# Weight parts, row copies and the unit table at other times between w_down and the units

## The edit

The last seven weight parts are filled at m = 7, 8, 12, 13, 14, 15, 20 instead of 13, 15, 19, 21, 23, 25, 27, and the eleven early ones are asked for one at a time, the second one pair of tiles later. GpSimd makes its empty rows after the last pair of w_down instead of the eighth. `row_j` gets a second buffer, and the row tails (weights and destination) are written for each half of a batch by itself. The second half of the rows is turned at stages 2, 7, 11, 18 (7 was 6). The unit table is cut into four pieces at m = 18 to 21 (all of it was at m = 17). `hf`, the shared expert's gelu output, moves to another part of `tmp`, ScalarE and VectorE no longer wait for the x2 transposes ahead of the stages, and TensorE waits for the last three x2 sums at m = 1 instead of m = 0. In the pairs, x2_high comes after the first tanh of a pair and x2_low one slot later. The base rows of the output are all stored after the loads of the weight parts, four superchunks before the units' first loads and four after them.

```diff
@@ -39,6 +39,8 @@
 LAG = 3
 STAGES = 4 * SUPERS
 BATCH_AT = (0, 4, 9, 16)
+SECOND_AT = (2, 7, 11, 18)
+TABLE_AT = (18, 19, 20, 21)
 BT = 8
 PLACE_AT = 128
 BLOCK = 1024
@@ -57,7 +59,7 @@
 PARTS = ((0, 0), (0, 1), (1, 0), (1, 1), (2, 0), (2, 1), (3, 0), (8, 0), (8, 1), (3, 1), (4, 0), (4, 1),
          (5, 0), (5, 1), (6, 0), (6, 1), (7, 0), (7, 1))
 EARLY_PARTS = 11
-FILL_AT = (13, 15, 19, 21, 23, 25, 27)
+FILL_AT = (7, 8, 12, 13, 14, 15, 20)
 X_CHUNKS = (0, 2, 6, 12, 20, TILES)
 LATE = PIECES // 2 - 4
 PIECE_AT = {1: ((0, 2, 4, 4, 5, 6),), 2: ((0, 1, 2, 3, 3, 4), (4, 5, 6, 7, 7, 8))}
@@ -148,7 +150,7 @@
         ones16 = sb("ones16", [P, P], F16)
         chosen = sb("chosen", [P, BT, E], F16)
         carry = sb("carry", [P, 2, E], F32)
-        row_j = sb("row_j", [P, BT, TOP_K], U32)
+        row_j = sb("row_j", [P, 2, BT, TOP_K], U32)
         w9 = sb("w9", [P, BT, SLOTS], F32)
 
 
@@ -198,7 +200,7 @@
         xt = tmp[:, 2048:3072].bitcast(F16).rearrange("p (s h k c) -> p s h k c", s=XRING, h=2, k=KD)
 
         stage = [tmp[:, 1024:2048], tmp[:, 3072:4096]]
-        hf = [tmp[:, 2048 + 512 * i:2560 + 512 * i] for i in range(2)]
+        hf = [tmp[:, 512 * i:512 + 512 * i] for i in range(2)]
         EXP = 4096
         H1_AT = SLOTS * EXP
 
@@ -306,13 +308,13 @@
          C_T1, C_T2, C_T3, C_T4, C_R) = range(20)
 
         def turns_before(m):
-            return sum(2 * (m > at + 1) + 3 * (m > at + 2) for at in BATCH_AT)
+            return sum(2 * (m > at + 1) for at in BATCH_AT) + sum(3 * (m > at) for at in SECOND_AT)
 
         def up_use(m):
             return m + turns_before(m)
 
         def row_use(s, b):
-            m = BATCH_AT[s // 2] + 1 + s % 2
+            m = SECOND_AT[s // 2] if s % 2 else BATCH_AT[s // 2] + 1
             return min(m + 1, STAGES) + turns_before(m) + b
 
         def weight_use(b):
@@ -407,21 +409,15 @@
                 sp.dma_start(stage[i % 2].rearrange("p (k c) -> p k c", k=HT if m else KD), src).then_inc(d_stage[i % 2], 16)
 
             for n in range(PAIRS):
-                if n == RNN_FROM - 1:
-                    sp.wait_ge(x2_new, 1)
-                    load_part(0)
-                    load_part(1)
-                if n >= RNN_FROM and n - RNN_FROM + 2 < EARLY_PARTS:
-                    load_part(n - RNN_FROM + 2)
+                if n >= RNN_FROM - 1 and n - RNN_FROM + 1 < EARLY_PARTS:
+                    load_part(n - RNN_FROM + 1)
                 sp.wait_ge(x2_lo, n + 1)
                 for dst, src in ((xh_t, x2h[n % 2]), (xl_t, x2l[n % 2])):
                     sp.dma_start_transpose(dst[:, 2 * n:2 * n + 2, :, :].rearrange("p j k c -> p (j k) c"),
                                            src).then_inc(d_x2[n % 4], 16)
             for i in range(EARLY_PARTS, len(PARTS)):
                 load_part(i)
-                if i - EARLY_PARTS < 4:
-                    store_base(i - EARLY_PARTS)
-            for s in range(4, 6):
+            for s in range(4):
                 store_base(s)
             sp.wait_ge(table, TABLE_STEPS)
             sp.wait_ge(d_dummy, 16)
@@ -449,7 +445,7 @@
                 else:
                     refill(i // RING, i % RING)
                 if i == RING - 1:
-                    for s in range(6, SUPERS):
+                    for s in range(4, SUPERS):
                         store_base(s)
             with sp.Fori(E // RING, TURNS - 1) as g:
                 for u in range(RING):
@@ -486,7 +482,7 @@
             assert n == CONSTS, n
 
 
-            pool.wait_ge(down, 8)
+            pool.wait_ge(down, PAIRS)
             pool.memset(empty[:, :], 0.0).then_inc(empty_made, 1)
             pool.wait_ge(empty_made, 1)
             pool.memset(empty32[:, DST_AT:DST_AT + 1], NOWHERE).then_inc(empty_made, 1)
@@ -502,11 +498,11 @@
             def superchunk_rows(s, between=None):
                 b, first = s // 2, 4 * (s % 2)
                 pool.wait_ge(row_idx, b + 1)
-                pool.wait_ge(row_tail, 2 * b + 2)
+                pool.wait_ge(row_tail, 2 * s + 2)
                 pool.wait_ge(bank_free, row_use(s, 1) + 1)
                 for tt in range(first, first + 4):
                     for j in range(TOP_K):
-                        to_rows(rows[:, tt, :].bitcast(I16), row_j[:, tt, j:j + 1], d_rows[s])
+                        to_rows(rows[:, tt, :].bitcast(I16), row_j[:, b % 2, tt, j:j + 1], d_rows[s])
                     if tt == first + 2 and between is not None:
                         pool.wait_ge(filled, HALVES)
                         fill(between)
@@ -843,11 +839,13 @@
                                       ident16[:, :])
                 mm.then_inc(w9_tr, 1)
 
-            pe.wait_ge(x2_new, PAIRS)
+            pe.wait_ge(x2_new, PAIRS - 3)
             pe.wait_ge(b1_ready, 1)
             pe.wait_ge(e_lo, PARTS.index((E, 1)) + 1)
             for m in range(STAGES + LAG):
                 t = EARLY + 2 * m
+                if m == 1:
+                    pe.wait_ge(x2_new, PAIRS)
                 if m < STAGES:
                     hidden_up(m)
                 if t < T:
@@ -859,16 +857,16 @@
                     places(b)
                     row_turn(2 * b, 0)
                     row_turn(2 * b, 1)
-                if m - 2 in BATCH_AT:
-                    b = BATCH_AT.index(m - 2)
+                if m in SECOND_AT:
+                    b = SECOND_AT.index(m)
                     row_turn(2 * b + 1, 0)
                     row_turn(2 * b + 1, 1)
                 if m >= LAG:
                     hidden_down(m - LAG)
                 if t + 1 < T:
                     rnn_step(t + 1)
-                if m - 2 in BATCH_AT:
-                    weight_turn(BATCH_AT.index(m - 2))
+                if m in SECOND_AT:
+                    weight_turn(SECOND_AT.index(m))
 
 
             pe.wait_ge(e_lo, 2 * SLOTS)
@@ -1096,11 +1094,13 @@
                 x2_high(n)
             for n in range(4, PAIRS):
                 ints = [IT * (n // 4) + IT + it for it in NEXT[n % 4]] if n < PAIRS - 4 else []
-                if n > 4:
+                if n == RNN_FROM:
                     x2_high(n - 1)
                 for slot in range(RNN_SLOTS):
                     if n >= RNN_FROM:
                         rnn_tanh((n - RNN_FROM) * RNN_SLOTS + slot)
+                    if slot == 0 and n > RNN_FROM:
+                        x2_high(n - 1)
                     if slot < len(ints):
                         o_integers(ints[slot], ints[slot] % IT, False)
                     if slot == 2 and n >= RNN_FROM:
@@ -1137,8 +1137,6 @@
                                          ACT.Copy)
                 ins.then_inc(bank_free, 1)
 
-            for n in range(4):
-                act.wait_ge(d_x2[n], 32 * 4)
             for m in range(STAGES + LAG):
                 t = EARLY + 2 * m
                 if m < STAGES:
@@ -1149,17 +1147,17 @@
                     gelu_pass(m, 1)
                 if m - 1 in BATCH_AT:
                     rows_out(2 * BATCH_AT.index(m - 1), 0)
-                if m - 2 in BATCH_AT:
-                    rows_out(2 * BATCH_AT.index(m - 2) + 1, 0)
+                if m in SECOND_AT:
+                    rows_out(2 * SECOND_AT.index(m) + 1, 0)
                 if t + 1 < T:
                     rnn_tanh(t + 1)
                 if m in BATCH_AT:
                     half_tanh(BATCH_AT.index(m))
                 if m - 1 in BATCH_AT:
                     rows_out(2 * BATCH_AT.index(m - 1), 1)
-                if m - 2 in BATCH_AT:
-                    rows_out(2 * BATCH_AT.index(m - 2) + 1, 1)
-                    weights_out(BATCH_AT.index(m - 2))
+                if m in SECOND_AT:
+                    rows_out(2 * SECOND_AT.index(m) + 1, 1)
+                    weights_out(SECOND_AT.index(m))
                 if m in FILL_AT:
                     part_high(EARLY_PARTS + FILL_AT.index(m))
 
@@ -1494,7 +1492,7 @@
                 for slot in range(RNN_SLOTS):
                     if n >= RNN_FROM:
                         rnn_low((n - RNN_FROM) * RNN_SLOTS + slot)
-                    if slot == 0 and n > 4:
+                    if slot == (1 if n > RNN_FROM else 0) and n > 4:
                         x2_low(n - 1)
                     if slot < len(ints):
                         o_split(ints[slot], ints[slot] % IT)
@@ -1575,13 +1573,19 @@
                 link(dve.tensor_tensor(place_j[:, :, 0, :], pick1, place, ALU.mult))
                 link(dve.tensor_tensor(place_j[:, :, 1, :], pick2, place, ALU.mult))
                 link(dve.tensor_reduce(place_2, place_j[:, :, :, :], AX.X, ALU.add))
-                if b:
-                    dve.wait_ge(d_rows[2 * b - 2], 128)
-                    dve.wait_ge(d_rows[2 * b - 1], 128)
-                dve.tensor_copy(row_j[:, :, :], place_2).then_inc(row_idx, 1)
-                dve.tensor_copy(rows32[:, :, W_AT:W_AT + SLOTS], w9[:, :, :]).then_inc(row_tail, 1)
-                dve.tensor_copy(rows32[:, :, DST_AT:DST_AT + 1],
```

(66 more changed lines are left out.)

## The computation

```python
def _L0_ffn_ref(x, w_gate, w_up, w_down):
    ...
    o = act_qdq(gate * up)
    return o @ lpbq_dequant(w_down).T

def _L1_cond_ref(x, h0, Wx, Wh, b):
    ...
    def step(prev_h, xw_t):
        next_h = jnp.tanh(prev_h @ Wh + xw_t)
        return (next_h, next_h)
    ...

def _L1_ffn_ref(hidden, router_w, router_b, sw1, sb1, sw2, sb2, rw1, rb1, rw2, rb2):
    ...
    router_probs = jax.nn.softmax(flat @ router_w + router_b, axis=-1)
    topk_probs, topk_idx = jax.lax.top_k(router_probs, TOP_K)       # TOP_K = 2, E = 8
    weights = jnp.zeros_like(router_probs).at[jnp.arange(T)[:, None], topk_idx].add(topk_probs)
    sh = jax.nn.gelu(flat @ sw1 + sb1, approximate=False)
    shared_out = (sh @ sw2 + sb2) / N_SHARED
    h1 = jax.nn.gelu(jnp.einsum('td,edh->teh', flat, rw1) + rb1[None], approximate=False)
    expert_out = jnp.einsum('teh,ehd->ted', h1, rw2) + rb2[None]
    mixed = jnp.einsum('ted,te->td', expert_out, weights)
    return (shared_out + mixed).reshape(b, s, d)

x = x + _L0_ffn_ref(_L0_cond_ref(x, cond_1024, ...), ...)
x = x + _L1_ffn_ref(_L1_cond_ref(x, cond_1024, ...), ...)
```

## Where the time went without the edit

| | us |
|---|---|
| median of 3 runs (lowest, highest) | 978.38 (976.96, 979.93) |
| profiled execution, its own time | 980.56 |
| span of the profile | 978.8 |
| TensorE matmul busy | 848.5 (87%) |
| VectorE busy | 623.3 (64%) |
| ScalarE busy | 502.6 (51%) |
| GpSimd busy | 216.0 (22%) |

### Profiler output for the unedited kernel

How to read it: one execution, slowest core, us unless ns; L and a number is a source line. 1 busy time by engine, 2 the same in 40 slices (tenths; PEclk the granted TensorE clock), 3 DMA queues, 4 the chain that set the end, 5 groups by cost and what they waited for, 6 DMA issues and landing times. The chain is left out here.

```text
span 978.8 us, 28297 instructions
## 1 busy us (share of the span) xinstructions
PE 848.5 (87%) x10512; PEld 640.4 (65%) x10513; DVE 623.3 (64%) x1370; ACT 502.6 (51%) x985; POOL 216.0 (22%) x179
## 2 busy tenths in 40 slices
PE   4888898895999777699679997989798999999991
PEld 4778888885444222244368885767566888888881
DVE  5556776787643899799856645444743565655651
ACT  4555666565543999588635534545553233332330
POOL 1000000000000000000000000666474465656554
PEclk9999999999999899999799997999999999999997
DMA  6831101111000000000025841243367577768753
GB/s 170 168 74 22 21 16 21 23 24 29 1 0 1 0 1 0 0 1 0 0 46 158 166 101 44 91 129 125 108 188 168 78 108 99 103 89 111 104 77 44
DMA packets 122062, 66.31 MB, mean 68 GB/s; under 512 B 90865, under 2 KB 115844, under 8 KB 121990
## 3 DMA queue, kind: packets, MB, share of 16 engines
q1 hardware_dynamic: 106094, 42.01, 21.5%
q0 software_dynamic: 15856, 23.27, 12.9%
q10 hardware_dynamic: 40, 0.01, 0.0%
HBM read 19.20 MB, written 28.27 MB: 48 GB/s over the span
## 5 line engine op out<-in xcount | busy, mean ns | idle before, releaser
L536 POOL DMA_INDIRECT out<-tmp,wt_l x78 | 123.5, 1583 | 100.5 <-issue 63.6
L1177 ACT ACTIVATE tmp<-ps,b_t 128x256 f32<-128x256 f32 x156 | 65.5, 471 | 145.2 <-PE ps L892 145.2
L665 PE MATMUL ps<-xh,wt_h 128*128 (+1 forms) x288 | 112.0, 389 | 30.0 <-DVE maxes L1397 22.5
L591 PE MATMUL ps<-big 128*128 128x64 f16 x3072 | 102.5, 193 | 19.0 <-DVE big L1286 15.3
L490 POOL MEMSET wt_l<- 128x532 f16 x1 | 0.5, 541 | 528.3 <-PE ps L691 528.3
L591 PEld LDWEIGHTS ps<-big 128*128 128x128 f16 x3072 | 95.6, 98 | 28.5 <-DVE big L1286 24.5
L892 PE MATMUL ps<-big 128*128 128x256 f16 x936 | 108.8, 273 | 4.0 <-issue 3.1
L665 PE MATMUL ps<-xh,wt_l 128*128 (+1 forms) x288 | 111.7, 388 | 0.0
L665 PE MATMUL ps<-xl,wt_h 128*128 (+1 forms) x288 | 111.5, 387 | 0.0
L1397 DVE TENSOR_REDUCE maxes<-big x72 | 87.7, 1220 | 35.5 <-ACT big L1037 28.7
L909 PE MATMUL ps<-big 128*128 x936 | 108.4, 273 | 0.0
(11 more groups left out here) (236 smaller groups left out, 1616.5 us busy)
## 6 DMA issues: line engine op xcount, KB each, us to landing
tmp<-in_L_ffn_rw SPq DMA_DIRECT2D x16, 512.0 KB, 4.3
out<-xn SPq DMA_DIRECT2D x16, 256.0 KB
rows<-wt_l POOLq DMA_DIRECT2D x1, 1862.0 KB, 9.8
xn<-in_x SPq DMA_DIRECT2D x2, 768.0 KB, 9.0
out<-tmp,wt_l POOLq DMA_INDIRECT x78
big<-in_L_cond_Wx SPq DMA_DIRECT2D x1, 1024.0 KB, 5.8
big<-in_L_cond_Wh SPq DMA_DIRECT2D x1, 1024.0 KB, 8.1
xn<-in_x SPq DMA_DIRECT2D x2, 512.0 KB, 6.6
```

Source lines behind the costliest of these rows:

```text
L536: pool.indirect_dma_start(out[:, :], bass.IndirectOffsetOnAxis(dst_i[:, at:at + 1], 0), yr[u][:, h * D:(h + 1) * D], None, bounds_check=T ...
L591: mm = pe.matmul(gate_ps(par, s)[:, u * N:(u + 1) * N], w[:, cols], hb[:, u, low, k * N:(k + 1) * N], start=False, stop=low == 1, skip_gro ...
L665: mm = pe.matmul(o, w[:, piece, k * P:(k + 1) * P], r[x][:, k, :, :], start=n == 0, stop=n == 5)
L1177: ins = act.activation(hfr[u % 2][:, ht * UROWS:(ht + 1) * UROWS], ps[:, 2 * (u % 2) + b, (ht % 2) * UROWS:(ht % 2 + 1) * UROWS], ACT.Gelu ...
```

## Forecast, written ahead of the run

The prediction took TensorE as busiest, stopping three times between w_down and the units; gains of 4.7 + 2 + 5.4 + 1 = 13 us gave 965 us, from 958 to 973, with chances 0.93 faster, 0.04 the same, 0.03 slower.

## On the chip

New time over old: 0.9843, so faster.

The changed kernel takes 963.01 us (median of 4 runs, 962.89 to 964.39) against 978.94 us (976.96 to 979.93) for the kernel before: a ratio of 0.9843, 95% interval 0.9824 to 0.9862, or 15.9 us. The profiled execution took 964.39 us, with a span of 962.7 us.

What follows compares the result with a forecast made beforehand.

Steps and rivals of the forecast that it cites:

- three of the four places: Stops of TensorE between w_down and the units: shared expert entry 4.7 us, second-batch rows 2 us, unit table 5.4 us.
- The entry: Entering the shared expert: ScalarE's 4.7 us wait for the last transposes into xl goes, counted once, not 4.7 + 2.8.
- TensorE's early start: Shared expert entry: first up-product starts three sums early; TensorE's 2.8 us stand for the last x2 sum not added.
- The row wait: VectorE's 5.6 us wait before writing row_j and TensorE's 2.4 us go; some may return at later batches: 2 us.
- The unit table: Table in four pieces: about 3.4 of TensorE's 4.0 us wait for xn and some 2 us of slow products return.
- The clock term: At the first stop, entering the shared expert, TensorE's clock may give 1 us more.
- Weight parts: Earlier weight parts go into stages where ScalarE and VectorE have slack: worth about nothing.

## Afterwards

### Why the prediction was right in its time and only partly in its sum

The kernel became 15.9 us faster, from 978.94 to 963.01 us, because TensorE no longer stands, or stands less, at four places between w_down and the units, nor runs slow products behind two of these stops: 4.5 us in the pairs of w_down, 4.7 us at the entry of the shared expert, 4.1 us at the rows of the second batch and 5.3 us at the unit table. For each, that part of the change was put back alone: the stretch it belongs to grew by 5.0, 6.7, 1.5 or 1.9 (two parts share the place of the rows), and 3.9 us, and the other three of these stretches by less than 1 us. For the rows and the table this is not the whole of what was gained there. The forecast was 965 us, from three of the four places and 1 us for the clock.

- **The pairs were left out of the sum.** The change also takes the first tanh of each pair of w_down ahead of x2_high, the instruction that rounds the sum of the pair before. The prediction counted no gain from this. Measured: a pair went from 7.29 to 6.82 us, over ten pairs, and the stretch of the pairs became 4.5 us shorter. ScalarE does its instructions in order; x2_high waited 1.95 us for the sum of the pair before, and the tanh that TensorE's next recurrence step needs stood behind it. TensorE's weight loads waited 0.5 us in each pair for that tanh and its low part; after the change they do not. With the old order alone put back these waits returned and the kernel took 968.75 us. The matmul busy share, 59.03 of 60 us in that stretch, hid the room: TensorE did 922 products there, and 976 after the change. The Trainium skill, "PSUM — Partial Sum Buffer", section "Engine vs sequencer instructions", says that ScalarE's queue is strictly first in, first out; the trace agrees, the first tanh of a pair starting 0.5 us after the x2_high ahead of it in all eleven pairs that have one. The Trainium skill, "Perfetto Trace Analysis", section "Identifying the Most-Contended Engine", says that matmul busy share is no good measure of how near a kernel is to TensorE's roofline, and names the share of the peak arithmetic and the busy share of the weight loads instead; the trace agrees: the matmul figure rose by 1.6%, the weight loads' from 49.75 to 53.31 us, 7.2%, beside 5.9% more products.

- **The entry was right.** The prediction said that ScalarE's 4.7 us wait for the last x2 transposes would go, and counted nothing on top for TensorE's early start on the first up-products. Measured: from the last x2_high to the first gelu 6.62 us before, 1.95 us after, 4.67 us less. With the waits alone put back and the early start kept the entry took 8.61 us and the kernel 969.80 us. The early start was not taken away alone, so what it is worth by itself is not shown.

- **The row wait was sized too small.** VectorE waited for the first rows' scatters before it could write the next row numbers into `row_j`, and TensorE stood 2.4 us behind it. The prediction counted 2 us, as a little of the wait could return at later batches. Nothing returned, and behind the stop TensorE's granted clock had also been 0.71 and 0.86 of full speed over eight us, by estimate 1.7 us more: 4.1 us in all. The prediction was right that a second buffer for the row numbers and the later turning of the rows belong together: with a single buffer the kernel took 965.36 us, with the rows turned a stage earlier 965.17 us, and the stretch lost 1.9 or 1.5 us, with a DMA wait of 4.1 us on VectorE or 4.0 us on ScalarE. In both the clock stayed up; one trace of each kernel does not show whether the shorter stop or chance did that.

- **The unit table came out as forecast, 5.3 us for 5.4, and by luck in its parts.** The stop for the sum into xn went from 4.0 to 1.2 us, 2.8 us instead of the 3.4 us in the sum, and the slow products behind it cost 3.0 us instead of 2 us; 0.4 us of both were given back by stage 24. With the table in one piece again the stop was 4.1 us, and the stretch lost 3.9 us: the slow products cost 1.4 us there, half of what they cost in the kernel before, for a reason that stays open. The time of that kernel, 965.36 us, is only 2.4 us above the changed one; the rest is within what the part ahead of the change varies from run to run.

- **The clock term was too large.** The prediction added 1 us for the clock at the first stop. In stages 0 to 6 only 0.4 us were gained, between the gelus of stages 0 and 1 (5.28 to 4.92 us). The clock still falls there: 0.75 and 0.83 over 592 to 600 us of the changed kernel, where it was 0.50 over 596 to 604 us before. In the changed kernel six up-products on the chain took 2.13 us, where they take 1.40 us at 606 us.

- **Weight parts were right at nothing.** The prediction gave the other times of the weight parts about nothing; with all of them timed as before the kernel took 963.18 us.

So 13 us were forecast for stretches in which 14.4 us were gained, and 4.5 us were missed; of these 19 us, 1.7 us were lost again from stage 31 on, and the profiled execution had spent 1.2 us more ahead of the change. Between the last stage and the units the changed kernel stands about as long as before (2.5 and 0.2 us against 2.2 and 0.7 us), but its clock then fell: the first unit's first 24 products took 4.47 us, where they took 2.81 us before. This loss is not shown to come from the change: with the single buffer for the row numbers put back as the only difference from the changed kernel these products took 2.81 us again, behind a stop of 2.5 us. The near hit is thus in part luck, a missed gain set off against losses that were not foreseen.

### What to carry to other kernels

On an engine that works in order, look at what stands ahead of the instruction that the longest chain waits for: an instruction that waits for something else, put one place later, gave 4.5 us here without removing any work. Count instructions in a stretch and look at the waits of the weight loads, not at matmul busy time alone, to see whether TensorE has room: 98% busy hid 6%. Price a stop of TensorE with the slow products that can follow it, which cost 1.4 to 3.0 us behind stops of 2.4 to 4.1 us and in some traces nothing behind stops of 2.2 and 2.5 us. And expect that two waits on one transfer both have to go before the whole price comes back: at the rows either wait alone kept 1.5 or 1.9 of 4.1 us.

### What the runs showed of the hardware that was not expected

After TensorE's stop of 2.4 us at the rows of the second batch the granted clock was 0.71 and 0.86 over the next two windows of 4 us, that is, 1.2 GHz for part of each and 2.4 GHz for the rest; after stops of 1.4 and 1.7 us at nearly the same place, in the kernels with one of the two parts put back, it stayed at 1.00. But the length of a stop does not settle it. Ahead of the first unit's products the clock stayed at 1.00 after stops of 2.23 us (the kernel before) and 2.47 us (a single buffer for the row numbers), and fell after 2.25 us (the unit table in one stretch) and 2.48 us (the waits for the transposes put back), to 0.67 and 0.73 over the 4 us up to the first gelu of the units. So a stop that is gone can give back more than its length in one execution and only its length in another.

The write of the empty rows now runs beside the last transposes. With the waits for them put back, they ended 7.3 us after the start of the last x2_high instead of 5.3 us, with the DMA engines at a share of 1.07 instead of 0.35.
